# V of head pairs 4 to 7 projected as side blocks of the first four attention passes

**Profile.** One profiled execution on the slowest core, in us unless ns is written; L12 is line 12 of the kernel. 1 busy time (PEld: TensorE's weight loads), 2 busy tenths in 40 slices (PEclk: granted clock), 3 DMA queues, 4 the chain that ended last, 5 costly groups with the idle time before them and its releaser, 6 DMA issues.

```text
span 2601.5 us, 66454 instructions; the slowest of 8 cores (2593.8 to 2601.5 us)
## 1 busy us (share of the span) xinstructions
PE 2312.9 (89%) x25425; PEld 1176.1 (45%) x25425; DVE 700.8 (27%) x1534; ACT 2267.4 (87%) x2390; POOL 486.9 (19%) x392
## 2 busy tenths in 40 slices
PE   3999979899989998999899989998999898778887
PEld 2444434444444444444444444444444444444443
DVE  4676512221221222112211221122212210000465
ACT  2444469999999999999999999999999999999632
POOL 1211112111211121122112211221112111000242
PEclk9999989999999999999999999899999999999999
DMA  7899853234323332333233333332323222000132
GB/s 201 255 253 273 233 168 123 99 112 134 122 99 108 105 124 99 111 103 123 99 117 97 122 99 119 95 122 99 113 93 123 99 83 66 2 2 2 42 114 81
DMA packets 93288, 301.17 MB, mean 116 GB/s; under 512 B 9131, under 2 KB 25645, under 8 KB 75958
## 3 DMA queue, kind: packets, MB, share of 16 engines
q1 hardware_dynamic: 88662, 277.54, 33.2%
q0 software_dynamic: 4320, 19.40, 3.4%
HBM read 265.18 MB, written 42.21 MB: 118 GB/s over the span
## 4 chain that ended last, share of the span: by engine, by line
PE 45%; ACT 41%; issue 9%; DVE 3%; DMA 2%; ACTq 1%; SPq 0%; POOL 0%; DVEq 0%; POOLq 0%
ACT PT L1305 40%; PE O L639 11%; PE S L619 11%; PE VP L550 9%; PE PR L504 6%; PE PR L658 1%; PE MO L807 1%; PE PTX L540 1%; DMA x<-xb 1%; PE PP L771 1%; PE PR L513 1%; ACTq L303 1%; PE MO L795 1%; DVE bnb L882 1%; DVE PT L1127 1%
## 5 line engine op out<-in xcount | busy, mean ns | idle before, releaser
L1305 ACT ACTIVATE PT<-S,Mb 128x1024 bf16<-128x1024 f32 x2048 | 2066.9, 1228 | 20.4 <-PE S L622 20.1
L619 PE MATMUL S<-Qb,Kb 64*128 64x512 bf16 x2048 | 775.2, 379 | 205.7 <-ACT PT L1305 158.6
L639 PE MATMUL O<-Vb,PT 128*128 128x65 bf16 x16384 | 862.3, 196 | 2.6 <-DVE oqm L1022 1.8
L639 PEld LDWEIGHTS O<-Vb,PT 128*128 128x128 bf16 x16384 | 618.0, 98 | 468.8 <-issue 468.8
L622 PE MATMUL S<-Qb,Kb 64*128 64x512 bf16 x2048 | 801.2, 391 | 0.0
L417 POOL TENSOR_TENSOR t<-sh,sin 128x512 f32<-128x512 f32 x160 | 204.3, 1277 | 1619.5 <-DVE sh L914 1619.4
L619 PEld LDWEIGHTS S<-Qb,Kb 64*128 64x128 bf16 x2048 | 189.6, 93 | 628.0 <-issue 622.8
L504 PE MATMUL PR<-xg,wkq 128*128 128x512 bf16 x1280 | 458.9, 384 | 14.0 <-DMA xg<-xscr 12.8
L914 DVE LOAD_MASK_SELECT sh<-PR x160 | 2.2, 14 | 909.3 <-PE PR L504 909.3
L550 PE MATMUL VP<-Kb,xg 128*128 128x512 bf16 x1024 | 231.6, 379 | 0.0
L1256 ACT CAST Vb<-VP 128x512 bf16<-128x512 f32 x128 | 75.9, 593 | 155.3 <-PE VP L550 155.3
(11 more groups left out here) (125 smaller groups left out, 1012.1 us busy)
## 6 DMA issues: line engine op xcount, KB each, us to landing
xg<-xscr SPq DMA_DIRECT2D x112, 1024.0 KB, 7.6
x<-xb SPq DMA_DIRECT2D x64, 512.0 KB, 9.0
cos<-cosK SPq DMA_DIRECT2D x128, 256.0 KB, 2.8
sin<-sinK SPq DMA_DIRECT2D x128, 256.0 KB, 3.3
vscr<-Vb SPq DMA_DIRECT2D x16, 1040.0 KB, 11.0
Vb<-vscr SPq DMA_DIRECT2D x32, 520.0 KB, 7.8
xscr<-xg SPq DMA_DIRECT2D x16, 1024.0 KB, 8.8
xres<-xb POOLq DMA_DIRECT2D x16, 512.0 KB, 3.8
```

The lines of the kernel that those rows point to most:

```text
L619: e.matmul(s[:, 0:512], k[0:64, kt * 128:(kt + 1) * 128], q[0:64, qc * 512:(qc + 1) * 512], start=True, stop=True, tile_position=(0, 0))
L639: i = e.matmul(OA[ab][:, j * 65:(j + 1) * 65], PT[J % 4][:, ab * 512 + j * 128: ab * 512 + (j + 1) * 128], Vb[h % 2][:, kt * VW + ab * 65: ...
L1305: e.activation(out=PT[J % 4][:], in_=S[J % 2][:], func=AF.Exp, bias=Mb[h % 2][:, qc:qc + 1], scale=LAM).then_inc(exp_done, 1)
```

**Starting point.**

| what | number |
|---|---|
| busy: TensorE, ScalarE, VectorE, GpSimd | 2312.9, 2267.4, 700.8, 486.9 us |
| V matmuls (line 550): count, busy in all | 1024, 231.6 us |
| stretch 0 to 320 us: TensorE busy, DMA | 279.44 us, 243 GB/s |
| stretch 345 to 355 us: TensorE busy | 0.00 us |
| stretch 2100 to 2356 us (last pass): TensorE, ScalarE busy | 205.82, 255.14 us |
| DMA sizes: `x` tile, `xg` store, V store of a group | 512, 1024, 1040 KB |

**Computes.**

```
# x: (2, 8192, 1024), 16 heads of 64, H = 1024
x = x + attn(layernorm(x))      # q, k, v = x @ w_qkv; rotary on q and k;
                                # softmax(q k^T / 8) v; then @ w_proj + b_proj
y = layernorm(x)
g = softmax over the two largest of (y[:, 0, :] @ Wr.T), 0 for the other experts
x = x + sum_e g[e] * (y @ A[e].T) @ Bw[e].T      # 8 experts of rank 64
```

**Change tried.** V of head pairs 0 to 3 stays in the projection stage; its store and its buffer halve. V of pairs 4 to 7 is projected in passes 0 to 3: in pass h, slot s, the block `V` has eight matmuls that project 128 rows (tile 4s + h) from the `xg` that K of the slot reads too. Its weights `wv1` lie in the buffer of `wproj`, which is loaded after pass 3. VectorE copies the block to `vst2`, and a store writes four heads of 260 bytes per partition. All side matmuls of a slot are spread over its steps 1 to 14 by number. The loads of V for a pass are issued at slot 6 instead of 2.

```diff
+VPASS = 4
+def third(h, s):
+    if s < 4:
+        return ("Q", h + 1, s), 8
+    if s < 8:
+        return ("NQ", h + 1, s - 4), 1
+    if s < 12:
+        more = (8, 1, 0, 0)[s - 8] if h + 1 < HP else 0
+        return ("C1", h, s - 8), 16 + more
+    return ("C2", h, s - 12), 16
...
+    cost = {"C1": 0.28, "C2": 0.2}
...
+            todo = [(("K", h + 1, g), 8)] if nx else []
+            if h < VPASS:
+                todo.append((("V", h, g), 8))
+            if nx or g >= 8:
+                todo.append(third(h, g))
+            whole = max(14, sum(n * cost.get(name[0], 1.0)
+                                for name, n in todo))
+            spent = 0.0
+            for name, n in todo:
+                runs = {}
+                for m in range(n):
+                    j = o + 1 + int((SLOT - 1) * spent / whole)
+                    lo, _ = runs.get(j, (m, m))
+                    runs[j] = lo, m + 1
+                    spent += cost.get(name[0], 1.0)
...
-                e.wait_ge(v_mm, 8 * (s + 1))
-            else:
-                e.wait_ge(pr_done, BLK["Q" if s < NQC else "K", hp, s] + 1)
+                e.wait_ge(v_mm, 4 * (s + 1))
+                return
+            e.wait_ge(pr_done, max(BLK["Q" if s < NQC else "K", hp, s],
+                                   BLK.get(("V", hp - 1, s), 0)) + 1)
...
+            def v_store_late(m):
+                h, s = divmod(m, NG)
+                kt = 4 * s + h
+                e.wait_ge(pr_free, BLK["V", h, s] + 1)
+                e.dma_start(
+                    out=vscr[4:8, :, kt * VW:(kt + 1) * VW].rearrange(
+                        "h p x -> p h x"),
+                    in_=vst2[m % 2].rearrange("p (h x) -> p h x", h=4)
+                    ).then_inc(d_v2[m % 2], 16)
...
-            for fc in range(2):
-                e.dma_start(out=wv_s[:, fc * 4096:(fc + 1) * 4096],
-                            in_=wv[:, fc * 4096:(fc + 1) * 4096]
-                            ).then_inc(d_wv, 16)
+            e.wait_ge(d_x[3], 16)
+            e.dma_start(out=wv_s[:, 0:4096], in_=wv[:, 0:4096]
+                        ).then_inc(d_wv, 16)
...
+                if g == 13:
+                    e.dma_start(out=wv1, in_=wv[:, 4096:8192]).then_inc(
+                        d_wv1, 16)
...
             def values(g, tl):
-                for fc in range(2):
-                    v = (4 * g + tl) * 2 + fc
-                    wait_pos(e, vev, v - 3)
-                    for c in range(CH):
-                        i = e.matmul(
-                            VP[v % 4][:],
...
+                v = 4 * g + tl
+                wait_pos(e, vev, v - 3)
+                for c in range(CH):
+                    i = e.matmul(
+                        VP[v % 4][:],
+                        xg_of(0, g)[:, c * 512 + tl * 128:
+                                    c * 512 + tl * 128 + 128],
+                        wv_s[:, c * 512:c * 512 + 512],
+                        start=(c == 0), stop=(c == CH - 1))
+                i.then_inc(v_mm, 1)
...
+                elif kind == "V":
+                    if h == 0 and name[2] == 0 and lo == 0:
+                        e.wait_ge(d_wv1, 16)
+                    for m in range(lo, hi):
+                        o = m * 512 + h * 128
+                        i = e.matmul(p[:], xg_of(h + 1, name[2])[:, o:o + 128],
+                                     wv1[:, m * 512:(m + 1) * 512],
+                                     start=(m == 0), stop=(m == CH - 1))
...
-                fill(h, j)
+                for name, lo, hi in SIDE[J]:
+                    side(name, lo, hi)
...
+            def values_take(h, s):
+                m = NG * h + s
+                p = written("V", h, s)
+                wait_pos(e, d_v2[m % 2], 16 * (m // 2))
+                e.tensor_copy(
+                    vst2[m % 2].rearrange("p (h a x) -> p h a x", h=4, a=2)[
+                        :, :, :, 0:64],
+                    p.rearrange("p (h a x) -> p h a x", h=4, a=2)
+                    ).then_inc(pr_free, 1)
```

More of the change, by code:

```diff
@@ L29, with side_blocks, at @@
 XR = 12
[L32 to L39, removed]
+VPASS = 4
[8 more added lines that the diff above has]
+    return ("C2", h, s - 12), 16
+def side_blocks():
+    b, steps = {}, [[] for _ in range(NIT)]
+    cost = {"C1": 0.28, "C2": 0.2}
     def put(*name):
         b[name] = len(b)
+    def at(j, h, name, lo, hi):
+        put(*name) if lo == 0 else None
+        steps[STEPS * h + j].append((name, lo, hi))
     put("cls")
@@ L59, in block_numbers @@
         nx = h + 1 < HP
[L60 to L72, removed]
-            else:
-                put("C2", h, s - 12)
+        for g in range(NG):
+            o = SLOT * g
+            if nx and g:
+                at(o, h, ("NK", h + 1, g - 1), 0, 1)
+            todo = [(("K", h + 1, g), 8)] if nx else []
[13 more added lines that the diff above has]
+                    spent += cost.get(name[0], 1.0)
+                for j in sorted(runs):
+                    at(j, h, name, *runs[j])
         if nx:
-            put("NK", h + 1, NG - 1)
-            put("BC", h + 1)
-        put("C3", h)
+            at(241, h, ("NK", h + 1, NG - 1), 0, 1)
+            at(245, h, ("BC", h + 1), 0, 2)
+        at(248, h, ("C3", h), 0, 1)
     for i in range(6):
         put("G", i)
-    return b
-BLK = block_numbers()
+    return b, steps
+BLK, SIDE = side_blocks()
+SIZE = {name: hi for step in SIDE for name, _, hi in step}
+DONE = [[name for name, _, hi in step if hi == SIZE[name]] for step in SIDE]
 def rope_no(hp, kind, s):
@@ L99, in sq_no @@
     return hp * 20 + n
[L102 to L110, removed]
 def build_fused():
@@ L143, in build_fused @@
         d_con, d_xc, d_wv = sem("d_con"), sem("d_xc"), sem("d_wv")
+        d_wv1, d_v2 = sem("d_wv1"), sems("d_v2", 2)
         d_wkq = sems("d_wkq", 2)
@@ L211, in build_fused @@
         cls_s = T("cls_s", [128, CH], F32)
+        vst2 = [T(f"vst2{i}", [128, 4 * VW], BF16) for i in range(2)]
         with contextlib.ExitStack() as px:
@@ L235, in build_fused @@
         wv_s, vst = Kb[1], Vb[1]
+        wv1 = wp_s[:, 0:4096]
         with contextlib.ExitStack() as p2:
@@ L283, in rope_dst, with head_cols @@
             return (Kb if kind == "K" else Qb)[hp % 2][:, s * 512:s * 512 + 512]
-        def head_cols(t, g, tl, fc):
-            o = (g % 2) * 4160 + fc * 2080
+        def head_cols(t, g, tl):
+            o = (g % 2) * 2080
             return t[:, o:o + 2080].rearrange(
@@ L339, in v_store @@
             def v_store(g):
-                e.wait_ge(vev, 8 * (g + 1))
+                e.wait_ge(vev, 4 * (g + 1))
                 e.dma_start(
-                    out=vscr[:, :, g * 520:(g + 1) * 520].rearrange(
+                    out=vscr[0:4, :, g * 520:(g + 1) * 520].rearrange(
                         "h p x -> p h x"),
-                    in_=vst[:, (g % 2) * 4160:(g % 2) * 4160 + 4160].rearrange(
-                        "p (h x) -> p h x", h=HP)).then_inc(d_vo[g % 2], 16)
+                    in_=vst[:, (g % 2) * 2080:(g % 2) * 2080 + 2080].rearrange(
+                        "p (h x) -> p h x", h=4)).then_inc(d_vo[g % 2], 16)
+            def v_store_late(m):
[7 more added lines that the diff above has]
+                    ).then_inc(d_v2[m % 2], 16)
             def vb_load(hp, j):
                 for i in range(2):
-                    e.wait_ge(d_vo[i], 16 * (2 * j + 2))
+                    if hp < 4:
+                        e.wait_ge(d_vo[i], 16 * (2 * j + 2))
+                    elif hp == 4:
+                        e.wait_ge(d_v2[i], 16 * (24 + 2 * j + 2))
+                    else:
+                        e.wait_ge(d_v2[i], 16 * 32)
                 e.dma_start(out=Vb[hp % 2][:, j * 2080:(j + 1) * 2080],
@@ L381, in sync_program @@
                 cs_load(n)
-                if s == 2:
+                m = n - NG - 3
+                if 0 <= m < VPASS * NG:
+                    v_store_late(m)
+                if s == 6:
                     if hp == 1:
@@ L386, in sync_program @@
                     else:
-                        e.wait_ge(o_done, STEPS * (hp - 1))
+                        e.wait_ge(o_done, STEPS * (hp - 1) + KT)
                         e.wait_ge(pr_done, BLK["C2", hp - 2, 3] + 1)
-                    for j in range(4):
-                        vb_load(hp, j)
+                    if hp != VPASS:
+                        for j in range(4):
+                            vb_load(hp, j)
+                m -= 1
+                if m // NG == VPASS - 1 and m % 4 == 3:
+                    vb_load(VPASS, m % NG // 4)
             for tt in range(NT):
@@ L404, in gpsimd_program @@
             e.memset(ones2[:], 1.0).then_inc(consts, 1)
-            e.memset(vst.rearrange("p (k x) -> p k x", x=65)[:, :, 64:65],
-                     1.0).then_inc(consts, 1)
-            for fc in range(2):
-                e.dma_start(out=wv_s[:, fc * 4096:(fc + 1) * 4096],
```

(124 more changed lines are left out.)

**Estimate beforehand.** TensorE, with DMA nearly a second bound, was taken to limit the projection stage (transfers after the change) and ScalarE the passes. The sum was 2602 - 45 + 10 = 2567 us, range 2530 to 2600.

**Outcome.** New time over old: 1.0234, so slower.

| kernel | median us | ratio to the kernel before (95% interval) |
|---|---|---|
| before, runs beside the change | 2634.86 | 1 |
| changed | 2663.51 | 1.0234 (1.0204 to 1.0264) |

The ratio compares undisturbed runs alone, in which the kernel before takes 2600 to 2602 us (the first median has two disturbed runs of four in it). The change makes the kernel 2.3% slower, some 61 us, where 35 us less were forecast. The profiled executions have spans of 2601.5 us (before) and 2660.9 us (after).

What follows compares the result with a forecast made beforehand.

Steps and rivals of the forecast that it cites:

- The step that failed: Passes, four slots with K, V and Q: 24 projection matmuls give 15.7 us with bank waits instead of 15.1.
- a loss in four passes alone: Passes given V matmuls: 16 slots with K, V and Q lose 0.6 us each, 10 us in all.
- The count of matmuls in these slots: Slots with K, V and Q: 24 projection matmuls, about 10 steps of 1.10 us and 5 of 0.88, 15.4 us.
- The price of V in the passes: Four passes with 128 V matmuls each: 10 us lost, only in slots with K, V and Q.
- The strongest other side: Passes: every V matmul costs 0.31 us, 39.7 us a pass against 21.7 of waiting; 72 us lost, time 2629 us.
- The gain of the projection stage: Projection stage: sixteen groups give back 2.8 us each, 45 us rather than 116, as transfers become the limit.
- the size of a group: Projection stage: a group takes 15.0 us instead of 17.8, from 4.3 MB left at 272 to 300 GB/s.
- the new limit: Projection stage: transfers bound each group at 15.0 us once half the V matmuls leave, where TensorE would need 10.6.

**Why the prediction was wrong.**

The prediction was 2567 us, from 45 us saved in the projection stage and 10 us lost in four passes. The measured time was about 61 us above the kernel before: the projection stage became 53.0 us shorter, and the passes, from the first exponential to the last, 113.2 us longer.

- **The main cause.** The rewritten loop of VectorE takes out a slot's third block before it squares K; the kernel before did it the other way round. The norm of K, one matmul over the squared block at the start of the next slot, then waits behind Q's last matmul, its shuffle (0.73 us), its multiplication (0.67 us) and a square of up to 1.32 us, and TensorE, whose next scores stand behind the norm, is still for up to 2.2 us: 79.0 us over the passes, 1.1 us before. With the square of K alone put ahead again, the same change took 2569.94 us, 1.0% less than the kernel before (ratio 0.9899, 0.9868 to 0.9930). With the order alone turned round in the kernel before, without any V in the passes, it became 3.0% slower (1.0304, 1.0266 to 1.0343).
- **The step that failed** is the one that gave a slot with K, V and Q "with bank waits some 15.7 instead of 15.1" us. It counted TensorE's matmuls and left out what they wait for on VectorE. The slots 1 to 4 of passes 0 to 3, which each begin with the norm that waits behind a Q block, took 17.7 to 19.5 us (worked out from the exponentials' starts). The prediction also counted a loss in four passes alone: the same slots took 17.0 to 18.4 us in passes 4 to 6 as well, where there is no V.
- **The count of matmuls in these slots was nearly right.** With the square of K alone put ahead, the slots 1 to 3 of passes 0 to 3, which carry K, V and Q, took 15.8 to 16.1 us. A step with two projection matmuls was put at 1.10 us; in TensorE's timeline of the changed kernel, pass 0, it lasts from 352.10 to 353.20 (start us, duration us):

```profile
352.10 0.39 PE L668 MATMUL S<-Qb,Kb 64*128 64x512 bf16 x1
...
352.42 0.42 PE L688 MATMUL O<-Vb,PT 128*128 128x65 bf16 x8
352.67 0.60 PE L555 MATMUL PR<-xg,wkq 128*128 128x512 bf16 x2
353.20 0.39 PE L668 MATMUL S<-Qb,Kb 64*128 64x512 bf16 x1
```

- **The price of V in the passes** was put at 10 us. With the square of K ahead the passes took 2110.5 against 2092.3 us, so it was 18.2 us (22.1 by the median of the eight cores). Of it 9.9 us lie in the slots 1 to 3 with K, V and Q, as the forecast had it; the other 8.3 us lie mostly in slots with K and V but no Q, which the prediction put at nothing because they carry no more matmuls than the Q slots before. Leaving out seven of each V block's eight matmuls as well gave back 11.1 us (14.1 by the median).
- **The strongest other side** (each V matmul at 0.31 us, 72 us lost, 2629 us) had the right sign and the wrong cause: it charged V's matmuls, which cost 18.2 us with all that belongs to them; the order cost the other 95.0 of the 113.2 us. Of these, 76.8 are waits for the square (79.0 less 2.2). The remaining 18.2 go with the granted clock: of the 28 slots of the changed kernel that begin with a standstill of 2.1 or 2.2 us, 14 then met half the clock. They took about 1.25 us more than the other 14 of the same passes (19.16 against 17.91 on average in passes 0 to 3, 18.36 against 17.11 in passes 4 to 6), an estimate of 17.5 us in all. No run took the clock apart.
- **The gain of the projection stage** was put at 45 us, with 15.0 us a group instead of 17.8. It was 53.0 us. From the first to the last V matmul the stage went from 287.3 to 243.7 us: 43.6 us less, and some 15.2 us for each of 16 groups. The other 9.4 us are an earlier start, which the prediction did not have. The V matmuls before and after (shortest, median and longest ns, first and last start in us):

```profile
L550 PE MATMUL VP<-Kb,xg x1024: 376/379/390, 51.7 to 339.0; 128*128 128x512 bf16 x171
L600 PE MATMUL VP<-Kb,xg x512: 376/379/634, 42.3 to 286.0; 128*128 128x512 bf16 x171
```

That the size of a group came out was, by the trace, luck: the transfers were named as the new limit, and though their share stood at 1.00, VectorE waited for them 2.8 us in all between 140 and 260 us. Its timeline shows a loop instead:

```profile
164.90 0.81 DVE L931 TENSOR_SCALAR PT<-x,mvb,rstd 128x1024 bf16<-128x1024 f32 x1
165.63 1.28 DVE L914 BATCH_NORM_STATS2 bnb<-x 128x6 f32<-128x512 f32 x2
...
167.14 0.40 DVE L956 TENSOR_TENSOR sq<-Kb 128x512 bf16<-128x512 bf16 x1
170.24 0.01 DVE L946 LOAD_MASK_SELECT sh<-PR  x1 [2.71 <-PE PR L555]
...
185.71 0.01 DVE L946 LOAD_MASK_SELECT sh<-PR  x1 [2.67 <-PE PR L555]
```

VectorE ends a group's normalisation, and then sits idle 2.7 us until those rows are transposed, copied and, behind a block of V, projected to K, which it takes before it goes on. K's takes of two groups start 15.47 us apart, and VectorE's work fills the other 12.8 us. That this loop is the limit is read from the trace alone; no run tried it.

**What to carry to other kernels.**

When a loop of one engine is rewritten from fixed steps to a list of finished blocks, compare the order of its instructions step by step: an instruction that has long been ready must not slide behind one that waits for the latest result, if another engine needs it next. Count a slot not only in the busy engine's work but along the path across engines that ends at its first in-order wait. A loss in passes that the moved work does not touch (here passes 4 to 6, with 269 to 273 us where there were 259 to 262) tells at once that the moved work is not its only cause.

**What the runs showed of the hardware.**

A square of 512 bf16 columns, both inputs in SBUF, takes 0.40 to 0.43 us in the kernel before, and up to 1.33 us in the changed one. The squares of K before and after (shortest, median and longest ns):

```profile
L924 DVE TENSOR_TENSOR sq<-Kb x128: 400/426/427, 63.0 to 2161.1; 128x512 bf16<-128x512 bf16 x128
L956 DVE TENSOR_TENSOR sq<-Kb x128: 399/421/1328, 53.6 to 2215.8; 128x512 bf16<-128x512 bf16 x128
```

In pass 5 of the changed kernel one starts 0.22 us after a multiplication of GpSimd (1708.30, 1.26 us) and ends 0.28 us after it, as if it had waited for it. The Trainium skill, page "SBUF — State Buffer", section "Who interferes with whom", says that a VectorE instruction with two SBUF inputs contends with a GpSimd instruction that reads SBUF; the trace agrees, with 1.32 against 0.42 us. All 28 long squares of the changed kernel began during such a multiplication and ended 0.28 us after it; the other 132, of K and of Q, met none and took at most 0.43 us. With the square of K put ahead, seven squares of Q began some 0.45 us before the end of a multiplication; they took 0.72 to 0.74 us and ended 0.28 us after it too. So the late order placed the square of K just where GpSimd begins to rotate Q, and about 0.9 us of each standstill of TensorE (1.32 less 0.42, an estimate) is this wait. No run took this part alone.

In pass 5 TensorE stood still for 2.10 us, ran on for about 1 us, and was then granted 0.54 of its clock over 3.5 us, nearly the lower of its two levels (1.2 of 2.4 GHz), though it was busy all that time. So a stall of 2 us made a slot longer by up to 3.3 us (18.4 against 15.1 in passes 4 to 6). It did not always: of the 28 standstills of the changed kernel 14 met the lower clock, and in passes 4 to 6 the slots of the others took 17.0 to 17.3 us. With VectorE's order alone turned round in the kernel before, 24 of 28 met it on the slowest core and 13 to 16 on the other seven; its passes took 2177.8 us there and 2156.2 to 2167.6 on those.
